# A transformer stage's attention: the score banks of even and odd heads taken in turn

### Which function is being tuned?

```python
B, DIM, DEPTH, HEADS, DH = 128, 64, 4, 4, 64           # 17 tokens an image
for i in range(DEPTH):
    h = _ln(x, attn_ln_g[i], attn_ln_b[i])
    q, k, v = (to_heads(t) for t in jnp.split(h @ Wqkv[i], 3, axis=-1))
    a = softmax(jnp.einsum('bhqd,bhkd->bhqk', q, k) * DH ** -0.5, axis=-1)
    o = jnp.einsum('bhqk,bhkd->bhqd', a, v)
    x = x + o.transpose(0, 2, 1, 3).reshape(B, 17, HEADS * DH) @ Wo[i] + bo[i]
    h = _ln(x, ff_ln_g[i], ff_ln_b[i])
    x = x + gelu(h @ W1[i] + b1[i]) @ W2[i] + b2[i]
```

### What does the change do?

The two banks get separate signals. TensorE computes the even heads' scores at the head of the slot, as soon as the even heads' two exponentials of the tile before are taken, with two unread mask products ahead of them; it computes the odd heads' scores behind the layer-norm transposes and in front of the transposes of the probabilities, with three unread mask products ahead of those. VectorE reduces the maxima in two instructions, one for each bank, and ScalarE signals after every two exponentials. Before the first slot there are 32 unread mask products.

```diff
--- before.py
+++ after.py
@@ -796,13 +796,15 @@
                                               bias=q_bias[:, l, n:n + 1])
                     last.then_inc(q_out, 1)
                 for l, t, i in vit_tiles(g, 2):
-                    act.wait_ge(peak_ready, i + 1)
                     if i >= 3:
                         act.wait_ge(pT_ready, i - 2)
-                    for h in range(HEADS):
-                        last = act.activation(P[i % 3][:, h, :], psS[0:T, h // 2, h % 2 * T:(h % 2 + 1) * T], ACT.Exp,
-                                              bias=peak[i % 3][:, h:h + 1], accum_out=mass[i % 3][:, 0, h:h + 1])
-                    last.then_inc(exped, 1)
+                    for odd in range(2):
+                        act.wait_ge(peak_ready, 2 * i + 1 + odd)
+                        for n in range(2):
+                            h = 2 * odd + n
+                            last = act.activation(P[i % 3][:, h, :], psS[0:T, odd, n * T:(n + 1) * T], ACT.Exp,
+                                                  bias=peak[i % 3][:, h:h + 1], accum_out=mass[i % 3][:, 0, h:h + 1])
+                        last.then_inc(exped, 1)
                 for l, c, j in vit_chunks(g, GELU_AT):
                     act.wait_ge(h1_ready, j + 1)
                     if j >= 2:
@@ -866,23 +868,25 @@
             fold_weights(3)
             pe.wait_ge(folded_out, LAYERS)
             pe.wait_ge(w_spread, LAYERS)
-            keep_busy(psQ, 16)
+            keep_busy(psQ, 32)
+
+            def scores(odd, l, t, i):
+
+                if i:
+                    pe.wait_ge(exped, 2 * i - 1 + odd)
+                pe.matmul(psS[0:T, odd, 0:2 * T], mask_left[:], mask_right[:, 0:2 * T], start=True, stop=False,
+                          skip_group_check=True)
+                j, at = l * CHUNKS + t // CT, t % CT * T
+                k = slice(DH * odd, DH * odd + DH)
+                for n in range(2):
+                    pe.matmul(psS[0:T, odd, n * T:(n + 1) * T], q[i % 2][k, n, :], hT[j % 3][k, at:at + T],
+                              start=False, stop=(n == 1), skip_group_check=True).then_inc(s_ready, 1)
 
             for g in slots:
                 for l, t, i in vit_tiles(g, 2):
                     pe.wait_ge(q_out, i + 1)
-                    keep_busy(psQ, 6)
-                    if i:
-                        pe.wait_ge(exped, i)
-                    for odd in range(2):
-                        pe.matmul(psS[0:T, odd, 0:2 * T], mask_left[:], mask_right[:, 0:2 * T], start=True, stop=False,
-                                  skip_group_check=True)
-                    j, at = l * CHUNKS + t // CT, t % CT * T
-                    for h in range(HEADS):
-                        k = slice(DH * (h % 2), DH * (h % 2) + DH)
-                        pe.matmul(psS[0:T, h % 2, h // 2 * T:(h // 2 + 1) * T], q[i % 2][k, h // 2, :],
-                                  hT[j % 3][k, at:at + T], start=False, stop=(h >= 2), skip_group_check=True)\
-                            .then_inc(s_ready, 1)
+                    keep_busy(psQ, 2)
+                    scores(0, l, t, i)
                 for l, c, j in vit_chunks(g, T1_AT):
                     pe.wait_ge(xh1_ready, j + 1)
                     if j:
@@ -904,6 +908,9 @@
                     for n in range(vit_size(c)):
                         last = pe.transpose(psT[0:D, n * T:(n + 1) * T], xh2[j % 2][:, n, :], ident[:])
                     last.then_inc(t2_ready, 1)
+                for l, t, i in vit_tiles(g, 2):
+                    keep_busy(psQ, 3)
+                    scores(1, l, t, i)
                 for l, t, i in vit_tiles(g, 4):
                     pe.wait_ge(p_ready, i + 1)
                     if i:
@@ -1047,16 +1054,17 @@
 
             for g in slots:
                 for l, t, i in vit_tiles(g, 3):
-                    dve.wait_ge(exped, i + 1)
+                    dve.wait_ge(exped, 2 * i + 2)
                     ch.step(dve.reciprocal(mass[i % 3][:, 1, :], mass[i % 3][:, 0, :]))
                     ch.settle()
                     dve.tensor_tensor(P[i % 3][:], P[i % 3][:], spread(mass[i % 3][:, 1, :], 2, T), ALU.mult)\
                         .then_inc(p_ready, 1)
                 for l, t, i in vit_tiles(g, 2):
-                    dve.wait_ge(s_ready, HEADS * (i + 1))
-                    dve.tensor_reduce(peak[i % 3][:].rearrange("p (o n) -> p o n", o=2),
-                                      psS[0:T, :, 0:2 * T].rearrange("p o (n k) -> p o n k", n=2),
-                                      AX.X, ALU.max, negate=True).then_inc(peak_ready, 1)
+                    for odd in range(2):
+                        dve.wait_ge(s_ready, HEADS * i + 2 * odd + 2)
+                        dve.tensor_reduce(peak[i % 3][:, 2 * odd:2 * odd + 2],
+                                          psS[0:T, odd, 0:2 * T].rearrange("p (n k) -> p n k", n=2),
+                                          AX.X, ALU.max, negate=True).then_inc(peak_ready, 1)
                 for l, t, i in vit_tiles(g, 6):
                     dve.wait_ge(o_ready, i + 1)
                     dve.tensor_tensor(X[:, t, :], X[:, t, :], psO[0:T, 0:D], ALU.add)\
```

### What does the profiler show before the change?

How to read it: one execution, slowest core, us unless ns; L and a number is a source line. 1 busy time by engine, 2 the same in 40 slices (tenths; PEclk the granted TensorE clock), 3 DMA queues, 4 the chain that set the end, 5 groups by cost and what they waited for, 6 DMA issues and landing times. The chain is left out here.

```text
span 1645.4 us, 24747 instructions
## 1 busy us (share of the span) xinstructions
PE 1237.2 (75%) x8225; PEld 888.2 (54%) x8226; DVE 1028.9 (63%) x1957; ACT 746.0 (45%) x1320; POOL 449.1 (27%) x495
## 2 busy tenths in 40 slices
PE   2999999914899999999934899955776776776540
PEld 1655558714677777777623577734544554554320
DVE  6999936741466666566645566536666666665448
ACT  3999996000256766666510366512333333333210
POOL 0000000011010011010012122146777777777500
PEclk9999999855899999999955799967888888888765
DMA  9557540003000000000002022261111111115720
GB/s 209 95 86 125 96 77 2 1 11 81 1 1 2 1 1 1 2 1 1 6 15 46 20 54 64 55 234 16 11 12 11 12 12 11 12 11 10 8 3 39
DMA packets 103778, 59.89 MB, mean 36 GB/s; under 512 B 40290, under 2 KB 102322, under 8 KB 102962
## 3 DMA queue, kind: packets, MB, share of 16 engines
q1 hardware_dynamic: 91890, 51.55, 14.9%
q0 software_dynamic: 11520, 5.18, 6.1%
q10 hardware_dynamic: 288, 2.10, 0.4%
HBM read 47.35 MB, written 12.50 MB: 36 GB/s over the span
## 5 line engine op out<-in xcount | busy, mean ns | idle before, releaser
L1668 POOL DMA_INDIRECT gathered<-src_table,node x360 | 344.4, 957 | 131.2 <-issue 120.3
L1769 PE MATMUL psum_r<-spread_val,hot_f 128*128 128x320 f32 x704 | 274.8, 546 | 133.9 <-DVE spread_val L1925 133.9
L1769 PEld LDWEIGHTS psum_r<-spread_val,hot_f 128*128 128x128 f32 x704 | 158.7, 237 | 203.0 <-issue 175.2
L1698 ACT ACTIVATE hot_f<-hot_b 128x1024 f32<-128x1024 bf16 x45 | 91.8, 2040 | 301.2 <-PE psum_r L1769 301.1
L757 POOL TENSOR_TENSOR stat_v<-stat_v,half_v 119x4 f32<-119x4 f32 x45 | 45.4, 1008 | 424.5 <-DVE stat_v L1023 424.5
L386 PE MATMUL acc_e<-by_col,w_ext 96*66 96x256 f32 x512 | 123.9, 388 | 24.4 <-ACT by_col L344 23.7
L344 ACT ACTIVATE by_col<-pix 96x2048 f32<-96x2048 f32 x32 | 125.1, 3910 | 30.3 <-DMA pix<-in_x_dram 25.2
L347 ACT ACTIVATE sq_col<-pix 96x2048 f32<-96x2048 f32 x32 | 125.6, 3926 | 4.8 <-PE acc_e L389 4.8
L1925 DVE TENSOR_TENSOR spread_val<-hot_tok_r,psum_r 128x1280 f32<-128x1280 f32 x88 | 126.9, 1484 | 0.0
L389 PE MATMUL acc_e<-sq_col,pick_sq 96*66 96x256 f32 x512 | 120.5, 381 | 2.3 <-ACT sq_col L347 1.4
L821 PE MATMUL psQ_v<-mask_right_v,mask_left_v 128*119 128x476 bf16 x472 | 113.5, 379 | 4.3 <-ACT q_v L795 3.0
(11 more groups left out here) (399 smaller groups left out, 2478.4 us busy)
## 6 DMA issues: line engine op xcount, KB each, us to landing
pix<-in_x_dram SPq DMA_DIRECT2D x96, 256.0 KB
expert_out<-eo_f SPq DMA_DIRECT2D x16, 392.0 KB
eo_m<-expert_out SPq DMA_DIRECT2D x1, 6272.0 KB
gathered<-src_table,node POOLq DMA_INDIRECT x360, 2.4
hidden<-H SPq DMA_DIRECT2D x16, 98.0 KB
hid<-hidden SPq DMA_DIRECT2D x1, 1568.0 KB
dst<-in_L_ffn_edge_index_dram ACTq DMA_DIRECT2D x1, 1024.0 KB
src<-in_L_ffn_edge_index_dram ACTq DMA_DIRECT2D x1, 1024.0 KB
```

What stands on the lines that cost most here:

```text
L1668: pool.indirect_dma_start(gathered[n][:, k, :], None, src_table, bass.IndirectOffsetOnAxis(ap=node[n][:, k:k + 1].bitcast(U32), axis=0))\
L1698: act.activation(hot_f[n][:], hot_b[n][:].rearrange("p i k -> p k i"), ACT.Copy).then_inc(cast, 1)
L1769: last = pe.matmul(psum[:, bass.ds(place, WIN * TF)], hot, spread_val[s][:, base:base + WIN * TF], start=False, stop=False, skip_group_che ...
```

### How long did it take before?

| | |
|---|---|
| median of three runs | 1645.3 us |
| profiled execution, its time | 1647.58 us |
| its span | 1645.4 us |
| the stage's scores, first to last | 434 to 818 us |
| TensorE busy, 440 to 800 us | 37.0 to 38.9 us of every 40 |
| VectorE busy there | 23.1 to 26.2 us of every 40 |
| ScalarE busy there | 22.1 to 27.7 us of every 40 |
| granted TensorE clock there | 1.00, but 0.96 in 600 to 640 and in 680 to 720 us |
| mask products that nobody reads, in the whole stage | 472, mean 379 ns |

### What was predicted before the run?

It took a chain through three engines to close each plain slot, with TensorE busy 37 to 39 of every 40 us. Plain slots +2, VectorE's +2, MLP -1, head +2, clock -3: about +2 us, so 1646 us, between 1626 and 1663.

### Faster or slower?

Slower: a run takes 4.2% more time than it did.

The changed kernel took 1730.86 us (median of four runs, 1707.72 to 1913.37), the kernel before 1674.42 us (four runs, 1643.3 to 1755.84). The ratio is 1.042, with a 95% interval of 1.027 to 1.057: slower.

The account below looks back on a forecast made before the run.

Parts of the forecast that it names:

- The chain of a plain slot: Plain slots, 4.37 us through three engines: taking the odd heads' two exponentials out of the chain saves about 0.7 of 1.53 us.
- The three unread products in the chain: Between scores and transposes of a plain slot: three mask products brought in by the odd scores add 0.6 to 0.7 us.
- The step that failed: Plain slots, scores to transposes: only mask products and a gap of about 0.1 us added; nothing to +0.1 us a slot.
- Slots bound by TensorE's own work: Slots with the MLP: one product less for one gap, about 0.1 us each in their favour, -1 us in all.
- Slots where VectorE holds TensorE up: 22 waits, 15.0 us: split maximum adds some 0.15 us, three early products fill part of the wait; +2 us in all.
- Waits for the exponentials: TensorE's 42 waits for the exponentials, 13.9 us: what the chain could win there is small.
- The forecast's other side: TensorE limits nearly every slot: one product less saves 0.2 us in 76, exponential waits go; 1617 us. Faster by over 2%: 0.1.
- The head: Before the first slot: 16 more products take some 3.2 us, 1.58 of it a wait for VectorE anyway; about +2 us.
- The clock: TensorE's clock in the stage: two short falls to 0.96 in two stretches may go, worth some 3 us.

### Why was the prediction wrong?

The prediction was no change to speak of, 1646 us within 1626 to 1663; the kernel became 4.2% slower by the measured ratio (1.027 to 1.057), and about 2.5% by the fastest runs of a later series (1685.65 against 1643.94 us). The main cause is that the score products of even and odd heads no longer run at the same time on TensorE: together they took 0.61 us a slot, parted they take 0.60 us for each half. One mask product moved between the halves of the kernel before, which brings only this loss and a second gap of 0.19 us between mask and scores, lengthened the stage from 383.5 to 426.0 us. In the changed kernel, putting the four products together again, with all five unread products ahead of them, brought the stage back from 417.4 to 382.8 us; with the unread products moved alone it was 406.2.

- **The chain of a plain slot: right in form.** The forecast took two exponentials out of it, for 0.7 us; from the transposes to the next scores it did fall by 0.69 us, from 3.42 to 2.73.
- **The three unread products in the chain: right.** They were put at 0.6 to 0.7 us and took 0.65. With all five at the head of the slot the stage was 406.2 us instead of 417.4, so their place cost 11.2 us.
- **The step that failed: the score products themselves, put at nothing.** The forecast added the unread products and a gap of about 0.1 us, which did come to 0.10, and called the sum "nothing to +0.1 us for a plain slot". It so treated the 0.95 us from scores to transposes as work that can be cut in two at the price of a gap. The 0.61 us of the four products were already two streams side by side, one for each half of the array's rows: their passes started in pairs, 0.01 us apart. Cut apart they make 1.21 us, so a plain slot grew by 0.66 us (4.37 to 5.03): 0.65 for the unread products, 0.60 for the lost overlap, 0.10 for the gap, 0.69 off. The sign was in the trace before: 608 passes of 288 ns mean that filled only 51.6 us.
- **Slots bound by TensorE's own work: wrong by the same term.** They were to win 0.1 us from one unread product less. The ten slots that hold the MLP's second product grew from 5.87 to 6.45 us on average.
- **Slots where VectorE holds TensorE up: the step right, the sign of the sum wrong.** VectorE's extra step was put at 0.15 us and took it (two maxima of 0.40 us for one of 0.65). But these slots were to cost 2 us in all, and TensorE's wait for VectorE's sums fell from 20.7 to 5.6 us, as more work stood ahead of it. This is where a part of the longer products was absorbed: over all slots the stage grew by 0.45 us each, less than the 0.66 of a plain slot.
- **Waits for the exponentials.** The forecast's other side let them vanish; they doubled, from 13.9 to 26.7 us, since two unread products cover less of the wait than six. With all five ahead of the even heads' scores they were 1.4 us.
- **The head: the total right, by luck.** It was put at +2 us, as 3.2 for the 16 more products less a wait of 1.58. The products took 3.8, the wait gave back only 0.8, and 0.9 came from the fewer unread products ahead of the first scores, which the forecast had left out. In a second trace of the changed kernel the head cost 0.8 us.
- **The clock: the dips gone as forecast, but as a side effect of the longer score products.** In the kernel before the two dips in the stage set in at 615.5 and 714.5 us, 0.6 and 0.7 us after TensorE had waited 1.23 us for VectorE's sums, and the six unread products behind each wait took 2.59 us instead of 1.42. The three traces with the score products together all have dips, the one with the change's five and 32 unread products too (0.96, 0.96 and 0.87 in three stretches), and wait 18.9 to 25.5 us for the sums. The four with the products parted have none, and wait 2.9 to 7.7 us. The forecast named no cause, so that this term came true was luck.
- **What is not the change's.** About 27.5 us between the two profiled executions come from a clock that fell in the untouched first stage; in another trace of the changed kernel it held, and the first score product came at 435.0 us, against 434.4 before. Without them the change still costs 36 to 37 us in the stage and its head. That alone makes some 1681 us, beyond the forecast's upper end of 1663.

That two products of 64 rows each can share the array is what the Trainium skill states in "TensorEngine Tiling (Array Packing)", section Key Properties: tiles of the array work independently and can load weights and multiply in parallel. The traces agree: 0.61 us for four products together, 1.21 us for the same four parted. The same page of the Trainium skill says under Restrictions and Gotchas that different row tiles cannot use one PSUM bank at the same time; no run here shows that. The kernel's banks, one for the even and one for the odd heads, keep to it.

### What carries over to other kernels?

Before products that use half of the rows are moved apart, compare their summed mean times with the time that they fill. Here 175 us of passes filled 51.6 us while the two halves ran in pairs, and 102.0 us when they did not: parting them doubled the time that they fill. A finer handshake is worth only what its chain waits for; where the engine that gets it is already busy for 37 to 39 us of every 40, count first what the new order adds to that engine. And unread products are free only where the engine would have stood still; between two links of the chain three of them counted in full, 0.65 us a slot.

### What did the runs show of the hardware?

The overlap of the two halves does not need them to alternate in the program: in the order even, even, odd, odd the four products also took 0.61 us. One product over all 128 rows between them was enough to end it (0.60 us for each half). TensorE's clock, on the other hand, fell at different points of the same code in different runs while the engine was busy. In one trace of the changed kernel it was 1.00 of full speed from 200 to 240 us, 0.50, the lower of its two levels, from 280 to 320 us, and 0.65, a mixture of the two, from 240 to 280 us, with TensorE busy for 39.5 of those 40 us. In another it was 1.00 from 240 to 300 us.
